# Two GNN layers: one tile of source rows a round fetched by one-row DMAs of SyncE and ScalarE

### What does this kernel compute?

```python
# layer 0 (loops: one edge from each node to itself)
h = x @ W
e = leaky_relu(a_src[src] + a_dst[dst], 0.2)
e = exp(e - segment_max(e, dst)[dst])
alpha = e / segment_sum(e, dst)[dst]
x = layernorm(x + tanh(segment_sum(h[src] * alpha[:, None], dst) + bias))
# layer 1
h = gelu(x @ W_pre + b_pre)
x2 = x + segment_sum(h[src] * edge_attr, dst)
y = gelu(gelu(x2 @ W1 + b1) @ W2 + b2)
x = layernorm(x + (x2 + y))
```

### What does the change do?

In each round but the first, one tile of the round's last group is no longer fetched by GpSimd (7 gathers in place of 8 in layer 0, 6 in place of 7 in layer 1). Its 128 rows are fetched by 128 DMAs of one row each into a tile `single`, from byte offsets that stand in registers. SyncE issues 100 of them in layer 0 and 70 in layer 1, ScalarE the other 28 and 58. The offsets are worked out ahead of the rounds (source number times bytes a row), stored to DRAM as `row_at`, and each round's are loaded to SBUF and from there to ten registers at a time. In layer 0 ScalarE issues 14 behind the exponentials of each of groups 1 and 2, and copies the fetched tile to `rows`. In layer 1 it issues 15, 15, 15 and 13 behind the feeds of groups 0 to 3, and VectorE multiplies the fetched tile from `single` in an instruction of its own. SyncE issues 56 rows after its index loads and 44 for the next round once `single` is free in layer 0, and 14 a group between its loads in layer 1.

```diff
 HOTS = 2
+AT_ONCE = 10
+BY_SYNC0, AHEAD0 = 100, 44
+BY_SYNC1 = 70
 
 
...
+        single = sb("single", [P, D2])
+        sync_at = upto[:, 0:P].bitcast(INT32)
+        act_at = run[:, 0:P].bitcast(INT32)
+        made_at = rowt[0:ROUNDS, 0, 0:2 * P].bitcast(INT32)
...
 
-        def gathered(g, it):
-
+        def rowed(it, u):
+
+            return u == SLOTS - 1 and not first(it) and it is not ROUNDS
+
+        def row_bytes(eng, reg, table, n):
+
+            at = eng.snap(reg, True, min_val=0, max_val=(N - 1) * n * 4)
+            return table.rearrange("n d -> (n d)").bitcast(BYTE)[bass.ds(at, n * 4)].rearrange("(a b) -> a b", a=1)
+
+        def row_place(p, n):
+
+            return single[p:p + 1, 0:n].bitcast(BYTE)
+
+        def fetch_rows(eng, name, numbers, regs_at, table, n, first_row, landed):
+
+            for a in range(*regs_at, AT_ONCE):
+                b = min(a + AT_ONCE, regs_at[1])
+                regs = [eng.alloc_register(f"{name}{k}") for k in range(a, b)]
+                eng.load(regs, numbers[0:1, a:b])
+                for k, reg in enumerate(regs, a):
+                    eng.dma_start(row_place(first_row + k, n), row_bytes(eng, reg, table, n)).then_inc(landed, 16)
+
+        def gathered(g, it, u):
+
+            if u == SLOTS - 1:
+                return 16 * ((TILES - 1) * it + TILES)
             return 16 * (TILES * it + (LAST_T if g is LAST else TILES))
 
         def booked(it, u):
...
 
+            def row_numbers0(it):
+                sp.dma_start(sync_at[:, 0:BY_SYNC0], row_at[bass.ds(it, 1), P:P + BY_SYNC0]).then_inc(sync_at_in, 16)
+
+            def rows_begun0(it, name):
+                sp.wait_ge(sync_at_in, SYNC_AT0 + 16 * it)
+                sp.sem_inc(sync_go, 1)
+                sp.wait_ge(single_free, SINGLE0 + it - 1)
+                sp.sem_inc(sync_go, 1)
+                fetch_rows(sp, f"row0_{name}_", sync_at, (0, AHEAD0), table0, D2, 0, sync_row)
+
+            def rows_ended0(name):
+                fetch_rows(sp, f"row0_{name}_", sync_at, (AHEAD0, BY_SYNC0), table0, D2, 0, sync_row)
+
             def load0(it, k):
                 if not first(it):
                     sp.wait_ge(e0.free, (it + 1) * SLOTS)
                 if it is ROUNDS - 1:
+                    rows_ended0(it)
                     return
                 if first(it):
                     sp.wait_ge(e0.dst[0], 16)
                 round_of(dst_i, dst, it, 1 - k, e0.dst[0], 1)
                 if not first(it):
                     round_of(src_i, src, it, 1 - k, e0.src[0], 1)
+                    rows_ended0(it)
+                else:
+                    sp.wait_ge(a_st, 16 * CHUNKS)
+                    sp.wait_ge(act_at_in, 32)
+                row_numbers0(it + 1)
+                rows_begun0(it + 1, it)
 
             def load_round1(it, k):
                 near = TILES - 1
...
 
+            SHARE1 = -(-BY_SYNC1 // SLOTS)
+            PORTION1 = [(k * SHARE1, min((k + 1) * SHARE1, BY_SYNC1)) for k in range(SLOTS)]
+            AHEAD1 = 3
+
+            def fetch_rows1(it, portion, name):
+                if portion == 0:
+                    sp.wait_ge(sync_at_in, SYNC_AT1 + 16 * it)
+                    sp.sem_inc(sync_go, 1)
+                    sp.wait_ge(single_free, SINGLE1 + it - 1)
+                    sp.sem_inc(sync_go, 1)
+                fetch_rows(sp, f"row1_{name}_", sync_at, PORTION1[portion], table1, D, 0, sync_row)
+
+            def load_rows1(it, u):
+
+                if first(it):
+                    return
+                if u < AHEAD1 and not second(it):
+                    fetch_rows1(it - 1, SLOTS - AHEAD1 + u, it)
+                if u == AHEAD1 - 1:
+                    sp.dma_start(sync_at[:, 0:BY_SYNC1], row_at[bass.ds(it, 1), 0:BY_SYNC1]).then_inc(sync_at_in, 16)
+                if u >= AHEAD1:
+                    fetch_rows1(it, u - AHEAD1, it)
+
             def load1(it, k):
                 for u in range(SLOTS):
                     load_attr(it * SLOTS + u, it, u)
+                    load_rows1(it, u)
                     if u == 0 and not first(it):
                         load_booked_src(it)
                     if first(it) and u == SLOTS - 2:
...
                         pool.sem_inc(g_go, 1)
-                    for j in range(TILES):
+                    for j in range(TILES - rowed(it, u)):
                         row_gather(place0(u, it)[:, j * D2:(j + 1) * D2], table0, src_i[:, k, u, j:j + 1], e0.rows[u])
 
             def gather1(it, k):
...
                         pool.sem_inc(g_go, 1)
-                    for j in range(TILES - booked(it, u)):
+                    for j in range(TILES - booked(it, u) - rowed(it, u)):
                         row_gather(rows[:, u, j * D:(j + 1) * D], table1, src_i[:, k, u, j:j + 1], e1.rows[u])
 
             rounds(pool, gather0, alone=2)
...
 
+            act.wait_ge(s_last, 16 * 3)
+            act.activation(made_at[:, 0:P], made_at[:, 0:P], ACT.Copy, scale=float(D * 4))
+            act.activation(made_at[:, P:2 * P], made_at[:, P:2 * P], ACT.Copy, scale=float(D2 * 4)).then_inc(s_const, 1)
+            act.wait_ge(s_const, 6)
+            act.dma_start(row_at, made_at).then_inc(act_at_in, 16)
+
...
-                    act.wait_ge(e0.rows[u], gathered(g, it))
-                act.activation(p_src, rows0(u, it)[:, :, D1], ACT.Copy).then_inc(t0.given, 1)
+                    act.wait_ge(e0.rows[u], gathered(g, it, u))
+                t = TILES - rowed(it, u)
+                if rowed(it, u):
+                    act.wait_ge(sync_row, SYNC_ROW0 + 16 * BY_SYNC0 * it)
+                    act.wait_ge(act_row, ACT_ROW0 + 16 * (P - BY_SYNC0) * it)
+                    act.activation(rows0(u, it)[:, t, :], single[:, :], ACT.Copy)
+                    act.activation(p_src[:, t:TILES], single[:, D1:D2], ACT.Copy).then_inc(single_free, 1)
+                act.activation(p_src[:, 0:t], rows0(u, it)[:, 0:t, D1], ACT.Copy).then_inc(t0.given, 1)
+
+            def load_row_numbers0(it):
+
+                act.dma_start(act_at[:, 0:P - BY_SYNC0], row_at[bass.ds(it, 1), P + BY_SYNC0:2 * P]).then_inc(act_at_in, 16)
+
+            def fetch_rows0(it, part):
+
+                half = (P - BY_SYNC0) // 2
+                if part == 0:
+                    act.wait_ge(act_at_in, ACT_AT0 + 16 * it)
+                    act.sem_inc(act_go, 1)
+                    act.wait_ge(single_free, SINGLE0 + it - 1)
+                    act.sem_inc(act_go, 1)
+                fetch_rows(act, f"row0_{part}_{it}_", act_at, (part * half, (part + 1) * half), table0, D2, BY_SYNC0, act_row)
 
             def weights(g, it, u, ws):
                 w = ws[0]
...
+                if rowed(it, SLOTS - 1):
+                    if u == 0:
+                        load_row_numbers0(it)
+                    if u in (1, 2):
+                        fetch_rows0(it, u - 1)
                 if u == SLOTS - 1 and it is not ROUNDS - 1:
                     away(g + 2, it + 1, 1, ws[2])
             act.wait_ge(s_const, 5)
...
                     feed(g + 1, it + (u + 1) // SLOTS, (u + 1) % SLOTS)
+                if rowed(it, SLOTS - 1):
+                    if u == 0:
+                        load_row_numbers1(it)
+                    if u < SLOTS - 1:
+                        fetch_rows1(it, u)
+
+            BY_ACT1 = (0, 15, 30, 45, P - BY_SYNC1)
+
+            def load_row_numbers1(it):
+
+                act.dma_start(act_at[:, 0:P - BY_SYNC1], row_at[bass.ds(it, 1), BY_SYNC1:P]).then_inc(act_at_in, 16)
+
+            def fetch_rows1(it, part):
+
+                if part == 0:
+                    act.wait_ge(act_at_in, ACT_AT1 + 16 * it)
+                    act.sem_inc(act_go, 1)
+                    act.wait_ge(single_free, SINGLE1 + it - 1)
+                    act.sem_inc(act_go, 1)
+                fetch_rows(act, f"row1_{it}_", act_at, BY_ACT1[part:part + 2], table1, D, BY_SYNC1, act_row)
 
             def final_due(it):
                 due(act, it, final)
...
 
+            def multiplied_row(it, u):
+                v.wait_ge(sync_row, SYNC_ROW1 + 16 * BY_SYNC1 * it)
+                v.wait_ge(act_row, ACT_ROW1 + 16 * (P - BY_SYNC1) * it)
+                at = slice((TILES - 2) * D, (TILES - 1) * D)
+                v.tensor_tensor(rows[:, u, at], single[:, 0:D], p_attr[:, at], ALU.mult).then_inc(single_free, 1)
+
             def multiplied_fetched(it, u):
...
                         multiplied_fetched(it, u)
-                    multiplied(it, u, tiles_of(g) - booked(it, u)).then_inc(e1_msg, 1)
+                    if rowed(it, u):
+                        multiplied_row(it, u)
+                    multiplied(it, u, tiles_of(g) - booked(it, u) - rowed(it, u)).then_inc(e1_msg, 1)
                     added(g, prev, w)
```

More of the change, by code:

```diff
@@ L26 @@
 BF16 = mybir.dt.bfloat16
+BYTE = mybir.dt.uint8
 ALU = mybir.AluOpType
@@ L101, in gnn @@
         table1 = nc.dram_tensor("table1", (N, D), FP32, kind="Internal").ap()
```

(27 more changed lines are left out.)

### What did one profiled run look like?

The page is one execution under the profiler, slowest core; times in us unless marked ns, Lnnn a source line. Parts: engine busy times, 40 slices in busy tenths (PEclk is TensorE's granted clock), DMA queues, the critical chain, the costliest instruction groups (busy, mean ns, idle before and its releaser), DMA issues.

```text
span 3726.5 us, 65212 instructions
## 1 busy us (share of the span) xinstructions
PE 2395.2 (64%) x16704; PEld 1951.4 (52%) x16705; DVE 2432.3 (65%) x6240; ACT 1284.7 (34%) x3893; POOL 2783.6 (75%) x2950
## 2 busy tenths in 40 slices
PE   6433343344344444444445989989988989999887
PEld 3333333333333333333334777777767777777776
DVE  7444444444466666566666777777777788888786
ACT  5433343434455555555553111111111221111222
POOL 7777777777777777777775777777777777777776
PEclk7555555555555555555557999999999999999998
DMA  4211111111112122122123333333333343343332
GB/s 101 44 42 41 42 43 42 44 42 43 42 43 44 44 44 44 43 43 46 43 45 101 90 94 90 95 94 93 95 91 95 93 96 91 97 97 95 93 95 70
DMA packets 336816, 254.46 MB, mean 68 GB/s; under 512 B 239277, under 2 KB 264370, under 8 KB 336539
## 3 DMA queue, kind: packets, MB, share of 16 engines
q0 software_dynamic: 94016, 146.16, 17.1%
q1 hardware_dynamic: 227905, 99.65, 11.1%
q10 hardware_dynamic: 14618, 6.14, 0.6%
HBM read 244.43 MB, written 7.25 MB: 68 GB/s over the span
## 4 chain that ended last, share of the span: by engine, by line
POOL 59%; issue 23%; PE 6%; DVE 4%; ACT 3%; DMA 1%; ACTq 1%; DVEq 1%; POOLq 1%; SPq 0%
POOL rows L699 58%; PE bank L1136 4%; ACT onehot L796 1%; PE bank L1123 1%; DMA rows<-table,src_i 1%; POOL hot L699 1%; DVE hot L1555 1%; DVE score L1411 0%; ACT pair L816 0%; ACT L839 0%; ACTq L788 0%; DVEq L1326 0%; DVE cand L1376 0%; ACTq L827 0%; DVE newp L1402 0%
## 5 line engine op out<-in xcount | busy, mean ns | idle before, releaser
L699 POOL DMA_INDIRECT rows<-table,src_i x2850 | 2697.3, 946 | 896.8 <-issue 855.8
L1136 PE MATMUL bank<-node,hot 128*128 128x288 bf16 x9310 | 1228.9, 294 | 27.9 <-issue 16.2
L1045 PE MATMUL bank<-onehot,rows 128*97 128x72 f32 (+1 forms) x3048 | 584.9, 369 | 795.8 <-ACT onehot L826 795.8
L1136 PEld LDWEIGHTS bank<-node,hot 128*128 128x128 bf16 x9310 | 931.5, 101 | 283.0 <-issue 19.9
L1045 PEld LDWEIGHTS bank<-onehot,rows 128*97 128x97 f32 x3048 | 530.9, 281 | 835.2 <-issue 773.4
L1555 DVE TENSOR_SCALAR hot<-node,key 128x642 bf16<-128x642 int16 x1862 | 870.4, 539 | 129.8 <-PE bank L1136 72.2
L950 ACT ACTIVATE pair<-dst_i 128x8 f32 (+1 forms) x196 | 35.2, 180 | 1183.6 <-DVE rows L1581 930.5
L796 ACT ACTIVATE onehot<-iota,far_dst 128x72 f32 (+1 forms) x1564 | 384.3, 328 | 23.2 <-ACT far_dst L793 0.4
L1389 DVE SCALAR_TENSOR_TENSOR other<-onehot,bank 128x576 f32<-128x576 f32 (+1 forms) x196 | 121.8, 621 | 399.5 <-ACT bank L809 309.6
L1123 PE MATMUL bank<-onehot,rows 128*96 128x40 f32 (+1 forms) x3128 | 306.6, 256 | 90.1 <-DVE rows L1586 50.0
L1123 PEld LDWEIGHTS bank<-onehot,rows 128*96 128x96 f32 x3128 | 295.4, 169 | 112.0 <-issue 87.7
(11 more groups left out here) (204 smaller groups left out, 1967.3 us busy)
## 6 DMA issues: line engine op xcount, KB each, us to landing
attr<-in_edge_attr_dram SPq DMA_DIRECT2D x190, 336.0 KB
rows<-table,src_i POOLq DMA_INDIRECT x2850, 2.4
node<-in_src_dram SPq DMA_DIRECT2D x39, 320.0 KB
attr<-in_edge_attr_dram SPq DMA_DIRECT2D x190, 48.0 KB
table<-x SPq DMA_DIRECT2D x12, 196.0 KB
node<-table SPq DMA_DIRECT2D x8, 288.0 KB, 5.0
table<-rowt ACTq DMA_DIRECT2D x15, 144.0 KB
out_dram<-rowt ACTq DMA_DIRECT2D x15, 144.0 KB
```

Source lines behind the costliest of these rows:

```text
L699: pool.indirect_dma_start(to, None, table, bass.IndirectOffsetOnAxis(ap=at, axis=0)).then_inc(landed, 16)
L1045: last = pe.matmul(total[:, 0:w], rows0(u, it)[:, j, 0:D1], wide(weights, w)[:, j, :], start=j == 0, stop=j == most - 1)
L1136: last = pe.matmul(p_got[t], hot[:, c % HOTS, i, t * P:(t + 1) * P], tab[:, a, :, :].rearrange("p k d -> p (k d)"), start=a == 0, stop=a = ...
```

### What were the times without the change?

| | |
|---|---|
| median of 3 runs | 3728.2 us (3726.43 to 3729.11) |
| the profiled execution | 3728.34 us, its span 3726.5 us |
| GpSimd busy over the span | 2783.6 us, 75% |
| TensorE, VectorE, ScalarE busy over the span | 64%, 65%, 34% |
| DMA queues: of GpSimd (q0), of SyncE (q1), of ScalarE (q10) | 17.1%, 11.1%, 0.6% of the 16 engines |

### Did it help?

Change in run time: +22.9%.

| | before | after |
|---|---|---|
| median of 8 runs, us | 3728.24 (3725.99 to 3729.11) | 4580.46 (4568.87 to 4585.44) |
| ratio | | 1.2287, 95% interval 1.2273 to 1.23 |
| span of the profiled execution, us | 3726.5 | 4588.4 |

The kernel became 852 us slower. The direction was forecast, the size was not: the range ended at 4040 us.

What follows compares the result with a forecast made beforehand. The prediction took GpSimd to bound the kernel before, and ScalarE's serial chain to cost time in layer 0's second half: 3728 - 20 + 160 - 20 = 3848 us, range 3700 to 4040.

Steps and rivals of the forecast that it cites:

- the three terms: First half of layer 0 gains about 20 us, its second half loses 160 us, layer 1 gains about 20 us.
- The gain, 95 us at most: Both layers, rounds 1 to 38: one gather fewer a round takes 95 us off if GpSimd stays the bound.
- ScalarE's rows lie in layer 0's serial chain: Layer 0: ScalarE's 28 rows, between exponentials and next square masks, add about 13 us a round to the serial chain.
- The slack: Layer 0: ScalarE's wait for gathered rows can absorb its rows, 16 us a round in first half, 4.4 in second.
- SyncE's 100 rows "just fit" in 48.6 us: Layer 0: SyncE's 100 rows take about 45 us with loads and just fit a 48.6 us round.
- Layer 1 would gain 20 us: Layer 1: ScalarE mostly idle; of up to 47 us saved, SyncE's 70 rows and busy TensorE leave about 20.
- The 4000 us case: Both layers: if register addresses cost the full 0.52 us, SyncE itself sets the rounds and time passes 4000 us.

### Why the direction was right and the size wrong

The main cause of the 852 us is the time in which SyncE and ScalarE issue one-row DMAs and load the registers for them. Each row costs its engine 0.32 us for its DMA and 0.11 or 0.23 us for its part of a ten-register load, in order with all else that the engine does. With both shares as one DMA a portion and all else of the change kept, the kernel took 3665.86 us; with all rows one by one it took 4580.46 us. The mean rounds of the traces, times 19, give where the loss lies: about 120 us in the first half of layer 0, where a gain of 20 was forecast; about 270 us in its second half, where a loss of 160 was; about 450 us in layer 1, where a gain of 20 was. So of the three terms only the second had its sign right, and it gave the forecast its direction.

Below, "ScalarE's rows alone" is the run in which ScalarE's rows are one-row DMAs and SyncE's share is one DMA a portion; "SyncE's rows alone" is the reverse.

**The gain, 95 us at most: right as a bound.** It was worked out from 76 gathers of 1.25 us. With the issuing taken away 63 us came. Most of the rest, some 18 us, stayed in the second half of layer 0, which went from 50.6 to 50.3 us a round, since there the chain over ScalarE and VectorE is nearly as long as GpSimd's eight gathers a group. The second half of layer 1 gained 0.6 us a round in place of 1.25.

**ScalarE's rows lie in layer 0's serial chain: the mechanism was right, the term was mis-sized.** It was put at 13 us a round; 17 were measured. In the second half, rounds without a chunk of finished nodes went from 41.5 to 58.4 us, and they are 58.6 with ScalarE's rows alone. With both shares as one DMA a portion they took 44.3 us, so 14 of the 17 us came with the single rows and their loads. A batch of 14 rows adds 7.8 to 8.5 us between the exponentials and the next masks, where a load of ten registers takes 1.0 us in the first batch and 2.2 in the second, and the DMA that brings the offsets adds 1 us.

**The slack: mis-sized, more so.** It was read as ScalarE's total wait for gathered rows: 16 us a round in the first half and 4.4 in the second. With ScalarE's rows alone the first half settled at 52.7 us in rounds without a chunk. Less 17, if the rows cost there what they cost in the second half, the chain needed 35.7 us of GpSimd's 49.9, so by this estimate there were 14 us to spare, less than the 17 added: the forecast gain of 20 us became a loss even without SyncE. In the second half the rounds' mean went to 65.0 us; less 17 that is 48.0 of 50.6, by estimate some 2.6 us and not 4.4. In the kernel before, the waits there stand in rounds of about 58.5 us that hold a chunk, some 11 us each, and the rounds of 41.5 us between them have none. Why their total is more than this estimate of the slack is not shown.

**SyncE's 100 rows "just fit" in 48.6 us: this step failed.** They were put at 45 us with loads, from rows of 0.33 to 0.45 us. The DMAs alone took 33.4 us, as at the low end of that. But the loads had been given little and took 17.4 us, which makes 51, and index loads, the fetch of the offsets and waits bring a round to 55.7 us with SyncE's rows alone. With the loads cheaper (eight registers at a time, 9.9 us a round) the same 100 rows did fit in the first half: 48.7 us a round, and 52.0 in the second.

**Layer 1 would gain 20 us: this step failed, and it is half of the loss.** Its rounds went from 43.7 and 44.2 to 54.3 and 57.3 us. ScalarE was called mostly idle, which it is by busy time, but it feeds each group's edge features to PSUM, and with its rows alone each batch of 15 or 13 rows kept it 7.8 to 9.6 us from the next feed. The 58 rows take ScalarE 22 us a round and their loads 13, together 35 of a round of 44: with ScalarE's rows alone layer 1 took 52.6 and 55.8 us a round. The last batch stands right ahead of its use. In the trace after (start, duration, instruction, and in brackets the idle time and its end):

```profile
3541.12 5.60 ACTq L515 DMA_DIRECT2D single<-table  x13
3547.70 0.25 DVE L1739 TENSOR_TENSOR rows<-single,pair 128x96 f32<-128x96 f32 x1 [7.10 <-DMA single<-table]
3547.87 0.75 DVE L1733 TENSOR_TENSOR rows<-rows,pair 128x576 f32<-128x576 f32 x1
3548.53 0.22 DVE L1749 TENSOR_TENSOR acc<-acc,bank 96x72 f32 x1
3548.86 2.83 PE L1275 MATMUL bank<-onehot,rows 128*96 128x72 f32 x16 [8.40 <-DVE acc L1749]
```

VectorE waits 7.1 us for the 13 rows, 285.3 us over 38 rounds, and TensorE 8.4 us behind it. TensorE then runs at the lower of its two clocks, 1.2 GHz: granted was 0.50 of full speed from 3548.5 to 3551.5 us, and its 16 matmuls take 2.83 us where 1.50 are usual. The mean granted clock from 2600 to 3600 us was 0.87, where it had been 0.95 before, so a part of layer 1's loss came through the clock; how much was not measured apart. Nor was a second buffer in place of the one `single` tried, which would take the last batch from right ahead of its use. SyncE is not much faster: with its 70 rows alone layer 1 took 50.4 and 53.3 us a round.

**The 4000 us case was named, for another reason.** It had rows cost 0.52 us at SyncE. They cost about that, 0.49 us (27.4 us for 56), but as DMA and load together, and not as a dearer DMA with a register address, which costs no more than the fixed one seen before.

Together, from the kernel with both shares as one DMA a portion at 3666 us: SyncE's rows alone make it 4269, ScalarE's alone 4488, both 4580. With both, but each engine's ten registers loaded once a layer and used again, it took 4061 us, so loads are 519 us and row DMAs 395.

### What carries over to other kernels?

When work moves to a queue that looks idle, add up every instruction of one item there, the load of its address as well as the DMA, and lay the sum beside the round and not beside the engine's busy time. With ten registers a load, one-row DMAs cost 0.43 to 0.55 us each of an in-order engine here, so 128 of them cost 55 us or more to replace one gather of 1.25 us of GpSimd. Slack is the longest chain's distance from the bound, read where the chain runs unhindered (here the short rounds of 41.5 us), and not the sum of waits.

### What did the runs show of the hardware?

- A load of ten registers from SBUF took 1.1 us or 2.3 us on SyncE, always the same one for the same offset: 1.1 to 1.3 us at offsets that are a multiple of 16 bytes, 2.3 us at those 8 bytes past one. With eight registers it was 0.7 to 0.8 us and 1.9 us. A load of one register took 0.28 us (the kernel before, ScalarE: 271/278/290 ns).
- The Trainium skill (DMA: Bandwidth & Descriptors, "Latency and other measured facts") has a floor of about 600 ns for `tensor_load`. The one-register loads here lie below it, at 0.28 us, and four registers took 0.57 us at an aligned offset; the measurement decides.
- A one-row DMA of 392 bytes took SyncE 0.228 us, less than the 0.29 us of one with a fixed address at the start of the kernel before, and the address in a register added one move of 29 ns.
